# A graph layer with a gated mixture of experts: another order of loads and of every engine's work, mostly at the start

**Trace summary.** How to read it: one execution, slowest core, us unless ns; L and a number is a source line. 1 busy time by engine, 2 the same in 40 slices (tenths; PEclk the granted TensorE clock), 3 DMA queues, 4 the chain that set the end, 5 groups by cost and what they waited for, 6 DMA issues and landing times.

```text
span 452.2 us, 8031 instructions
## 1 busy us (share of the span) xinstructions
PE 429.9 (95%) x2482; PEld 369.1 (82%) x2482; DVE 356.5 (79%) x1026; ACT 320.5 (71%) x751; POOL 304.3 (67%) x266
## 2 busy tenths in 40 slices
PE   6678878999999999999999999999999999999996
PEld 6666656888888888888888888888888888887886
DVE  5555876989788889798888889898887887656743
ACT  0145877797969878787969878797969786666551
POOL 2137697898786869697886869796886867513221
PEclk9956997999999999999999999999999999999999
DMA  7998939876878585958768576959766323141451
GB/s 223 253 251 162 190 82 225 203 214 140 187 191 168 184 180 179 203 180 182 188 169 193 163 161 184 205 172 192 210 147 156 105 76 118 25 147 33 137 182 36
DMA packets 76199, 74.57 MB, mean 165 GB/s; under 512 B 9544, under 2 KB 69724, under 8 KB 76156
## 3 DMA queue, kind: packets, MB, share of 16 engines
q1 hardware_dynamic: 70674, 69.85, 62.5%
q10 hardware_dynamic: 5482, 4.21, 4.0%
HBM read 69.25 MB, written 4.78 MB: 164 GB/s over the span
## 4 chain that ended last, share of the span: by engine, by line
PE 85%; DMA 4%; POOL 4%; SPq 3%; ACT 2%; issue 1%; DVE 0%; ACTq 0%
PE bank L1142 19%; PE bank L1035 18%; PE bank L1037 17%; PE bank L1036 17%; PE bank L1082 6%; DMA e_sb<-L_ffn_expert_w 4%; PE bank L1105 3%; PE bank L1151 2%; PE bank L1051 2%; POOL adj_lo L460 2%; PE bank L1089 2%; SPq L258 1%; SPq L263 1%; POOL h1e_lo L467 1%; PE bank L1159 0%
## 5 line engine op out<-in xcount | busy, mean ns | idle before, releaser
L460 POOL TENSOR_TENSOR adj_lo<-adjT,adj_hi 128x512 fp32r<-128x512 f32 x112 | 143.5, 1293 | 17.8 <-ACT adj_hi L828 17.8
L467 POOL TENSOR_TENSOR h1e_lo<-h1e,h1e_hi 128x512 fp32r<-128x512 f32 x48 | 61.9, 1290 | 85.1 <-ACT h1e L938 85.1
L1142 PE MATMUL bank<-e_sb,h2e 128*128 128x128 f32 x768 | 99.4, 276 | 0.0
L937 ACT ACTIVATE h1e_hi<-bank,bias_cols 128x512 fp32r<-128x512 f32 x96 | 65.7, 684 | 46.6 <-PE bank L1037 46.2
L1142 PEld LDWEIGHTS bank<-e_sb,h2e 128*128 128x128 f32 x768 | 94.4, 192 | 3.1
L655 DVE SCALAR_TENSOR_TENSOR h2e<-bank,neg_eb,gate_all 128x512 f32<-128x512 f32 x96 | 70.5, 736 | 10.2 <-DMA gate_all<-gate_rows 5.3
L575 DVE STREAM_TRANSPOSE adjT<-raw 128x512 f32<-128x512 f32 x112 | 73.7, 685 | 3.3 <-POOL adj_lo L460 3.3
L828 ACT ACTIVATE adj_hi<-adjT 128x512 fp32r<-128x512 f32 x112 | 68.3, 628 | 0.0
L938 ACT ACTIVATE h1e<-bank,bias_cols 128x512 f32<-128x512 f32 x96 | 65.6, 683 | 0.0
L1035 PE MATMUL bank<-adj_hi,xn_lo 128*128 128x512 f32 x112 | 47.4, 423 | 3.5 <-POOL adj_lo L460 3.4
L645 DVE TENSOR_TENSOR h1e_lo<-h1e,h1e_hi 128x512 fp32r<-128x512 f32 x48 | 41.7, 868 | 7.3 <-ACT h1e L938 7.2
(11 more groups left out here) (119 smaller groups left out, 824.8 us busy)
## 6 DMA issues: line engine op xcount, KB each, us to landing
raw<-adj SPq DMA_DIRECT2D x54, 512.0 KB, 9.0
gate_all<-gate_rows SPq DMA_DIRECT2D x48, 512.0 KB, 5.4
x<-x SPq DMA_DIRECT2D x16, 256.0 KB, 2.7
y_out<-y SPq DMA_DIRECT2D x16, 256.0 KB, 5.7
x_perm<-x SPq DMA_DIRECT2D x60, 64.0 KB, 2.6
raw<-adj ACTq DMA_DIRECT2D x8, 128.0 KB, 5.0
raw<-adj SPq DMA_DIRECT2D x8, 128.0 KB, 5.2
raw<-adj ACTq DMA_DIRECT2D x4, 256.0 KB, 8.1
```

Source lines behind the costliest of these rows:

```text
L460: nc.gpsimd.tensor_tensor(adj_lo[:, n % SLOTS, :], adjT[:, n % RING, :], adj_hi[:, n % SLOTS, :].bitcast(F32), ALU.subtract).then_inc(s_ad ...
L467: nc.gpsimd.tensor_tensor(h1e_lo[:, e % 2, :], h1e[:, e % 2, :], h1e_hi[:, e % 2, :].bitcast(F32), ALU.subtract).then_inc(s_h1lo["pool"], 1)
L937: nc.scalar.activation(h1e_hi[:, e % 2, :], z1[e % 2][:, :], ACT.Relu, bias=eb1_col[:, e:e + 1])
L1142: last = mm(acc[:, n], h2e[:, e % 2, n], e3_sb[:, e, :], start=(e == 0 and k == 0), stop=False, skip_group_check=True)
```

**Starting point.**

- time, median of 3 runs: 451.74 us (449.66 to 453.9)
- the profiled execution: its time: 454.07 us
- the profiled execution: its span: 452.2 us
- TensorE busy: 429.9 us (95%)
- VectorE / ScalarE / GpSimd busy: 356.5 / 320.5 / 304.3 us
- moved by DMA: 74.57 MB, mean 165 GB/s
- TensorE's granted clock, mean: 0.974

**Task.**

```python
# x (8, 1024, 128), adj (8, 1024, 1024), float32; 6 experts, 2 chosen per row
def gnn(x, adj):
    h = (1.0 + eps) * x + einsum('bnm,bmd->bnd', adj, x)
    return relu(h @ W1 + b1) @ W2 + b2                 # W1 (128, 256), W2 (256, 128)

def ffn(f):
    rh = relu(f @ router_w1 + router_b1)
    top_w, top_i = top_k(softmax(rh @ router_w2 + router_b2), 2)
    w = softmax(top_w)
    h1 = relu(einsum('bsd,edh->bseh', f, expert_w1) + expert_b1)
    h2 = relu(einsum('bseh,ehf->bsef', h1, expert_w2) + expert_b2)
    out = einsum('bsef,efo->bseo', h2, expert_w3) + expert_b3
    return sum(take_along_axis(out, top_i[..., None], axis=2) * w[..., None], axis=2)

x = x + gnn(layernorm(x), adj)
x = x + ffn(layernorm(x))
```

**Modification.** The second half of tile 2's and tile 3's adjacency loads goes over ScalarE's queue later, or anew; the loads of x, of the second and third expert weights and of the gates change places. The first norm is done for each half of x by itself. The bias terms are split straight from PSUM, without two tiles in between. The last tile's result is finished and stored in two halves on two queues. ScalarE does a first activation that nothing uses. The start-up lists and the loops of all engines are reordered. The diff, without declarations, the removed norm and split, GpSimd's longer lists and the loops of VectorE and ScalarE:

```diff
-                sp.dma_start(out[b, h * TN:(h + 1) * TN, :].rearrange("(k p) d -> p k d", p=P), y[:, h]) \
+                k = slice(0, KT // 2 if t == NT - 1 else KT)
+                sp.dma_start(out[b, h * TN:(h + 1) * TN, :].rearrange("(k p) d -> p k d", p=P)[:, k], y[:, h, k]) \
...
+                        if t == 1:
+                            load_x(0)
                 else:
-                    load_adj(sp, t, (2, 3) if t == F32_TILES else range(Q))
+                    load_adj(sp, t, (2, 3) if t < 4 else range(Q))
...
@@ -373,30 +374,31 @@
             reload_adj(1)
             load_x_perm(2)
             load_x(0)
+            load_x_perm(3)
+            load_x(1)
+            reload_adj(2)
             load_e3()
-            load_x_perm(3)
-            reload_adj(2)
-            load_x(1)
-            load_x(2)
+            load_e2(sp)
             load_x_perm(4)
             reload_adj(3)
+            load_x(2)
             load_x_perm(5)
+            load_x(3)
             write_gates(0)
-            load_x(3)
             read_gates(0, 0)
 
             for i in range(0, NT + 2):
                 reload_adj(i + 4)
-                read_gate_parts(i - 1)
                 write_gates(i)
                 load_x_perm(i + 5)
+                read_gate_parts(i - 1)
                 read_gates(i, 0)
                 read_gates(i, 1)
                 store_y(i - 2)
+                load_x(i + 2)
                 read_gates(i, 2)
-                load_x(i + 3)
...
+            rsqrt_first(0)
             add_diagonal(0, 0)
-            rsqrt_first()
+            rsqrt_first(1)
             add_diagonal(0, 1)
             add_diagonal(1, 0)
             weight_low(0)
             add_b2(0)
+            add_diagonal(1, 1)
             rsqrt1(2)
-            add_diagonal(1, 1)
+            weight_low(1)
+            add_b2(1)
+            rsqrt1(3)
             rsqrt2(0)
-            weight_low(1)
             weight_low(2)
-            rsqrt1(3)
             xn_low(2)
...
+            def first_variance(h):
+                dve.wait_ge(s_ln1, (h + 1) * LN_STEPS)
+                v_.tensor_scalar(ve1[:, h], mv1[:, h, :, 1], LN_EPS, None, ALU.add).then_inc(s_ve_first, 1)
+
+            def norm_first(h):
+                dve.wait_ge(s_rstd_first, h + 1)
+                for k in range(HB):
+                    m = h * HB + k
+                    last = v_.tensor_scalar(xn_first[:, m, :], x_perm[:, m, :], mv1[:, h, k, 0:1],
+                                            rstd1[:, h, k:k + 1], ALU.subtract, ALU.mult)
+                last.then_inc(s_norm_first, 1)
...
+                for part in range(2 if t == NT - 1 else 1):
+                    k = slice(2 * part, 2 * part + 2) if t == NT - 1 else slice(0, KT)
+                    TT(y[:, t % 2, k].rearrange("p k d -> p (k d)"), acc[:, k.start * P:k.stop * P],
+                       x2[:, t % 4, k].rearrange("p k d -> p (k d)"), ALU.add).then_inc(s_fin, 1)
...
+                terms, (first, again, low) = acc[:, P:P + E], (cT_stack[:, i * E:(i + 1) * E] for i in range(3))
+                TT(first.bitcast(F32R), terms, eb3_col, ALU.add)
+                TT(again.bitcast(F32R), terms, eb3_col, ALU.add).then_inc(s_c, 1)
+                dve.wait_ge(s_c, 1)
+                TT(terms, terms, eb3_col, ALU.add).then_inc(s_c, 1)
+                dve.wait_ge(s_c, 2)
+                TT(low, terms, first, ALU.subtract).then_inc(s_c, 1)
...
             ln1_stats(0)
+            first_variance(0)
             ln1_stats(1)
-            first_variance()
+            first_variance(1)
+            norm_first(0)
             transpose_adj(0, 0)
             transpose_adj(0, 1)
-            norm_first()
+            norm_first(1)
             transpose_adj(0, 2)
             transpose_adj(0, 3)
             transpose_adj(0, 4)
             transpose_adj(0, 5)
             transpose_adj(0, 6)
             transpose_adj(0, 7)
+            h_lo(0)
             transpose_adj(1, 0)
+            ln1_stats(2)
             transpose_adj(1, 1)
-            h_lo(0)
+            ln1_stats(3)
+            residual(0)
             transpose_adj(1, 2)
+            ln2_stats(0)
             transpose_adj(1, 3)
-            ln1_stats(2)
-            residual(0)
-            ln2_stats(0)
             transpose_adj(1, 4)
-            ln1_stats(3)
             transpose_adj(1, 5)
             transpose_adj(1, 6)
             transpose_adj(1, 7)
-            split_bias_terms()
-            x_lo(0)
             transpose_adj(2, 0)
             transpose_adj(2, 1)
+            x_lo(0)
             transpose_adj(2, 2)
+            ln1_stats(4)
             transpose_adj(2, 3)
+            transpose_adj(2, 4)
+            less_max(0)
             h_lo(1)
-            less_max(0)
-            ln1_stats(4)
+            transpose_adj(2, 5)
             top_two(0)
-            transpose_adj(2, 4)
-            h1_low(0, 1)
             gate_parts(0)
             turn_gates(0)
+            transpose_adj(2, 6)
+            h1_low(0, 1)
+            transpose_adj(2, 7)
+            residual(1)
+            split_bias_terms()
+            ln2_stats(1)
+            h1_low(0, 3)
             copy_bias_terms()
-            transpose_adj(2, 5)
-            transpose_adj(2, 6)
-            h1_low(0, 3)
-            residual(1)
-            transpose_adj(2, 7)
-            ln2_stats(1)
...
+            def store_last_half():
+                act.wait_ge(s_fin, NT + 1)
+                k = slice(KT // 2, KT)
+                act.dma_start(out[B - 1, TN:2 * TN, :].rearrange("(k p) d -> p k d", p=P)[:, k], y[:, 1, k]) \
+                    .then_inc(s_out[1], 16)
+
+            def reload_adj_half(t):
+                act.wait_ge(s_tp, (t - 1) * MB)
+                load_adj(act, t, (0, 1))
...
             load_e1(act)
-            load_e2(act)
-            act.wait_ge(s_tp, MB)
-            load_adj(act, 2, (0, 1))
+            act.wait_ge(s_setup, 3)
+
+            nc.scalar.activation(no_use[:, :], ln_eps[:, :], copy)
+
+            h_hi(0)
             weight_high(0)
-            h_hi(0)
             h1(0, 0)
             h1(0, 1)
+            reload_adj_half(2)
+            weight_high(1)
             moments1(2)
-            weight_high(1)
             weight_high(2)
+            offset1(2)
+            moments1(3)
+            norm1(2)
+            moments2(0)
+            offset1(3)
+            xn_high(2)
+            offset2(0)
+            norm1(3)
+            norm2(0)
+            reload_adj_half(3)
+            x_hi(0)
+            adj_high(2, 0)
+            xn_high(3)
+            h_hi(1)
+            adj_high(2, 1)
+            router_hidden(0)
             weight_high(3)
-            offset1(2)
-            moments2(0)
-            norm1(2)
-            offset2(0)
-            xn_high(2)
-            moments1(3)
-            norm2(0)
-            offset1(3)
-            x_hi(0)
-            h_hi(1)
-            norm1(3)
-            router_hidden(0)
-            adj_high(2, 0)
-            adj_high(2, 1)
+            adj_high(2, 2)
+            moments1(4)
+            exp_logits(0)
             expert_h1(0, 0)
-            exp_logits(0)
-            adj_high(2, 2)
-            xn_high(3)
+            h1(1, 0)
+            adj_high(2, 3)
+            adj_high(2, 4)
+            exp_difference(0)
             expert_h1(0, 1)
-            moments1(4)
-            exp_difference(0)
-            adj_high(2, 3)
-            expert_h1(0, 2)
-            h1(1, 0)
             h1(1, 1)
             offset1(4)
-            adj_high(2, 4)
+            adj_high(2, 5)
+            norm1(4)
+            expert_h1(0, 2)
+            xn_high(4)
             expert_h1(0, 3)
-            norm1(4)
-            adj_high(2, 5)
-            xn_high(4)
             adj_high(2, 6)
             adj_high(2, 7)
 
...
@@ -1190,7 +1209,6 @@
             gin2(0)
             aggregate(1, 0)
             aggregate(1, 1)
-            sum_biases()
             aggregate(1, 2)
             aggregate(1, 3)
             aggregate(1, 4)
@@ -1198,29 +1216,32 @@
             aggregate(1, 6)
             aggregate(1, 7)
             xn2_transposed(0)
-            bias_terms_in_rows()
             router1(0)
             expert1(0, 0)
             logits(0)
+            gin1(1, 0)
+            aggregate(2, 0)
             expert1(0, 1)
-            aggregate(2, 0)
-            gin1(1, 0)
+            expert1(0, 2)
+            aggregate(2, 1)
+            gin1(1, 1)
+            aggregate(2, 2)
+            gin2(1)
+            sum_biases()
             expert2(0, 0)
-            gin1(1, 1)
-            expert1(0, 2)
+            expert2(0, 1)
             expert1(0, 3)
             expert1(0, 4)
-            aggregate(2, 1)
-            expert2(0, 1)
-            aggregate(2, 2)
-            gin2(1)
+            expert1(0, 5)
             aggregate(2, 3)
-            expert1(0, 5)
+            bias_terms_in_rows()
             aggregate(2, 4)
```

(114 more changed lines are left out.)

**Outcome.** Slower: a run takes 1.7% more time than it did.

The changed kernel takes 460.09 us (median of 4 runs, 457.51 to 460.27), the kernel before 451.75 us (449.66 to 453.9): a ratio of 1.0171, with a 95% interval of 1.0111 to 1.0231. It became slower. The profiled execution has a span of 458.3 us, against 452.2 us before; that execution of the kernel before took 454.07 us, more than its median, so the spans lie 6.1 us apart where the medians lie 8.3 us apart.

The account below looks back on a forecast made before the run. TensorE's matmuls bound the loop, so only the first 80 us could gain; loads and GpSimd limit that. Terms of about 3, 1.8, 3 and 2 us, some 10, were cut to 6 to 7, the store adding 0.4: 445.5 us, range 438.5 to 451.5.

Parts of the forecast that it names:

- loads bound how much earlier the data can come: Start-up, first 80 us: with GpSimd limiting the stage after, the reason to keep 6 to 7 us of some 10.
- About 3 of the 4.5 us: Start-up: h's low half ahead of the second tile's two transposes on VectorE removes about 3 us of TensorE's 4.5 us wait.
- 1.8 us: Start-up: moving the bias sum behind tile 2's first blocks removes TensorE's 1.8 us wait for the third expert weights.
- Another 3 us: Start-up: with the holes gone, the second tile's matmuls run mostly at the full clock, gaining 3 us.
- 2 us: Start-up: ScalarE's first adjacency blocks of tile 2, at 50.0 us behind the router, go ahead of it; may give 2 us.
- 0.4 us: End of the kernel: storing the last result in halves gives about 0.4 us.
- The loop: From 128 to 418 us TensorE's matmuls set the pace, busy 289.42 of 290 us; reordering can at best keep it.
- the strongest way to the other side: Loop: new order stalls 0.7 us in each of some 15 tiles, 10 us, about 455 us; slower by over 1%: 0.14.

**Why the prediction was wrong.**

The forecast was 445.5 us, a gain of 6 to 7 us in the first 80 us, with a loop that keeps its pace. The kernel became slower, 460.09 against 451.75 us. Two things went wrong: a new stall of 7 us that the forecast did not reckon with, and a gain that did not come even where the stall was taken out.

**The main cause.** At 47 us into the run VectorE reaches a step that the change had moved forward: the statistics of x for tile 4. It waits 7.16 us for that x. The low part of h of tile 1 stands behind it in VectorE's list, TensorE's next step needs it, and TensorE idles for 7.1 us. Two parts of the change had to meet for this. The statistics came ahead of the low part of h and of the router's maximum; and the load of x came to land at 54.1 us, 13 us after its issue, because half of tile 3's adjacency now goes out over ScalarE's queue 1.2 us ahead of it, while the second expert weights are still under way ahead of it in its own queue. With the statistics, and the two steps of other engines that use them, moved back alone, the wait was 1.1 us and the kernel took 1.0051 of the kernel before; with that load alone moved back, again 1.1 us and 1.0047; with both, 1.0042. The changed kernel took 1.0171, and 1.0136 in a second measurement. So the one stall is most of the loss, 0.9 to 1.3 of the 1.4 to 1.7% (the differences of these ratios); side by side, the changed kernel took 458.57 us and the one with both moved back 453.71 us. The traces agree: the norm of tile 1 is transposed on TensorE at 77.2 and 77.3 us in the two profiles of the changed kernel, and at 70.3, 69.2 and 69.9 us with the steps, the load and both moved back; before the change it was at 70.5 us.

**The step of the prediction that failed.** It reckoned that the rows of waits before the change would shrink, and took off a share for loads that come no earlier ("loads bound how much earlier the data can come"). It never asked which load each moved step would wait for, or what stands behind that step in its engine's list. It followed the low part of h of tile 0, which the change moved forward, and not that of tile 1 in the same list, which the change put behind the statistics. New waits were looked for only in the loop; in the start they were put at nothing, and one of them measured 7.1 us. The size of the gain failed as well: the forecast added up some 10 us of shrinking waits and kept 6 to 7 of them. With the stall taken out, the profiles have tile 1's norm only 0.2 to 1.3 us earlier than before the change, and the time is 1.0042 to 1.0051 of the kernel before, no gain at all. Other waits took the place of those that went:

**Term by term.**
- "About 3 of the 4.5 us" from the earlier low part of h of tile 0: TensorE's first layer began at 22.86 us instead of 24.32, 1.5 us. VectorE had h's part ready by 19.5 us, but TensorE then waited 4.5 us for the low part of the first weights, which GpSimd makes behind a diagonal that waits for a load until 21.4 us. This second wait could be read from the trace before: GpSimd had that low part ready only at 23.7 us, 0.6 us ahead of the layer. With the weights put ahead of the diagonal (and tile 3's load moved back) the layer began at 19.78 us, and the gain was lost to the loads: 7.9 us of waits for the second tile's transposes, and a time of 1.0025 of the kernel before, not to be told from 1.0047 without that step.
- "1.8 us" for the third expert weights: the wait is gone, as forecast.
- "Another 3 us" from the full clock: the granted clock from 25 to 48 us did rise, from 0.62 and 0.72 to 0.77 and 0.82. But TensorE was busy for 15.7 of these 23 us instead of 19.3, with 3.5 us of waits for the second tile's transposes. Tile 0's norm was still transposed 3.4 us earlier, at 42.8 us; then 3.0 us went to a low part that stands behind two transposes on VectorE, which waited 4.9 us for tile 2's data. At 46.4 us the changed kernel was 1.8 us ahead.
- "2 us" from ScalarE's earlier adjacency blocks: the first one came at 45.2 us instead of 49.9. TensorE first used one at 58.9 us instead of 52.0, as it stands in its list behind the layer that waited.
- "0.4 us" at the end: from the last matmul group's start to the end of the span it is 3.94 us with the store in halves, against 4.15 us: 0.2 us.
- The loop: that it keeps its pace was right. TensorE is busy 289.09 of 290 us, against 289.42. So the strongest way to the other side that the forecast named, a stall in every tile, was not the way it came. From tile 1's norm on TensorE to the end of the span it is 381.1 us, against 381.7 us before.

**On the loads.** The Trainium skill, in "DMA: Bandwidth & Descriptors", section "Issuing engines are not separate DMA queues", states that transfers started by different engines run on the same 16 DMA engines and interleave. The trace agrees: x went over SyncE's queue alone, and was held back by adjacency on ScalarE's queue. Issued at 40.7 us beside it, x was there at 54.1 us; issued at 39.1 us with that adjacency behind it, x was there at 45.1 us. That run moved the adjacency to another queue and to a later place at once, so which of the two counts is not shown. It was also held back by what stood ahead of it in its own queue: with the second expert weights taken out of it, x was there at 48.6 us.

**What stays open.** With both halves of the stall put back the kernel is still 0.42% slower than before (interval 0.03 to 0.80%). None of the runs isolates what makes up that rest, and the profiles do not show it: with both put back the span is 451.8 us, against 452.2 us in the profile before, of an execution that took 454.07 us where the median was 451.75. That the loads keep the forecast gain from coming is shown only where the first weights' low part was moved; for the rest of the stretch from 13 to 48 us it is argued. With the second expert weights alone taken out of x's queue, the wait fell from 7.1 to 4.1 us and the span to 454.6 us, but the ratio of 1.0160 does not confirm the gain.

**What to carry to other kernels.**

When a step is moved forward in an engine's list, look at what it waits for, and then at everything that stands behind it: a step that needs a late load belongs behind all that another engine is waiting for. When a load is moved to a second queue, ask which small load it will run beside: here two loads of 512 KB in front, on top of weights still under way, turned 256 KB of x into a wait of 7 us. And a wait row that goes away is a gain only if the next thing waited for is ready; where the loads are the limit, it can come back under another name.

**What the runs showed of the hardware.**

Small loads of one size took very different times to land, with what else was under way. The view of DMA issues from 38 to 56 us has the loads of x of 64 KB each; the last number is the median time from issue to landing, first before the change, then after it:

```profile
x_perm<-x SPq DMA_DIRECT2D x7, 64.0 KB, 2.0
```

```profile
x_perm<-x SPq DMA_DIRECT2D x8, 64.0 KB, 8.6
```

These loads took 2.0 us in the kernel before, where the DMA engines had idle stretches, and 8.6 us in the changed kernel, where they were busy throughout; all four quarters of one tile were there only 13 us after the first was issued. TensorE's granted clock was low through the stall, but it had fallen before it. TensorE idled for 3.0 us until 46.4 us, at 1.00; the clock was 0.50 from 47.3 us, while TensorE was busy, through the stall and on to 60.6 us, where it had been 1.00 before the change. In the kernel with tile 3's load moved back, which has no such stall, the clock was 0.50 from 44.0 to 52.2 us, behind a wait of 3.1 us. So the runs do not show that the stall itself cost clock.
